# An attention and FFN layer in fp32: head stacks as float32r, two heads per 128 partitions, built by DMA

## The chip, the cores and the metric

The kernel runs on one core of one Trainium2 chip. The metric is the time of one execution on the device, in microseconds (us). Five engines run their own instruction streams and wait for each other through semaphores: TensorE (PE), VectorE (DVE), ScalarE (ACT), GpSimd (POOL) and SyncE (SP), which only issues DMAs here.

## The reference

One sequence of 1024 tokens, width 256, 16 heads of 16 columns; inputs and outputs are fp32.

```
x = x + attn(layernorm(x))
    q, k, v = x Wq^T + bq, x Wk^T + bk, x Wv^T + bv;  q, k = rope(q), rope(k)
    scores = q k^T / 4, causal (-inf above the diagonal), softmax over keys
    out = attn v;  return out Wo^T + bo
x = x + ffn(layernorm(x))          # weights rounded to fp8 (e4m3) and used as fp32
    silu((x gate) * gate_scale) * ((x up) * up_scale), then (... down) * down_scale
```

## The kernel before

**Tiles.** The 1024 tokens are 8 tiles of 128 (t), in 2 chunks of 512 (c). The 16 heads are 4 groups of 4 (g). A *unit* is a (chunk, group): units 0 to 3 are chunk 0, units 4 to 7 chunk 1.

**Front part, per tile.** Layernorm on DVE and POOL, a transpose, Q and K in one fp32 product (`qk`, L1075), V (L1082), biases by DVE (L842, L846), rotary embedding (`rope` on POOL, `rope_cos` and `rope_sum` on DVE). Then the split: an fp32 value is written as three bf16 parts, and six of them (96 rows per head, `STACK = 6 * D`) are laid side by side in `parts` by ACT (`p1`, `p2`, L743 and L749), DVE (`rest` L872, `spread` L880) and POOL (`p3` L673). 32 bf16 transposes per tile (L1094) turn them into one column stack per head, and ACT (L753, 26 times) or DVE (L884, 6 times) copies each group of eight from PSUM into `q_stack` and `k_stack`.

**First pass, per unit: the row maxima.** Each piece is the product of one tile of queries with at most 512 keys for one head (L1107, one PSUM bank), or of two heads in two banks (`far`, L1119, 4 times). DVE takes the maximum: `reduce_max` (L926, L936), or on the diagonal a fused add of a causal mask and maximum (L921, 128 times), which is followed by a short read of its accumulator. There are 188 pieces: 184 of one head, 4 of two. `neg` (L949, L950) makes a unit's negated maxima, high and low part; PE turns them (`shift`, L1125), ACT copies them (L768) and SP writes them by DMA as two more rows of `q_stack`, where `k_stack` has ones. So the exponent's shift is part of the score product.

**Second pass, per unit.** Scores are computed with keys on the partitions, two heads at a time in two banks (L1138), ACT takes the exponential into `probs` (L762), POOL zeroes the upper triangle (L698), and PE multiplies by V and a column of ones, four heads in four groups of 32 columns of the array (`pv`, L1155, fp32). Then copy, turn back, divide (`norm`, L958).

**Back part.** Per tile: turn, project (L1177), residual, second layernorm. Per chunk: 6 steps of gate, up (L1195, float32r, high and low part of x), tanh, product, split (L801, L706), down (L1206), then scale, add and store. The FFN weights are rounded in 14 pieces by DVE and POOL in between.

**What sets the order.** The program is straight-line. `plan_steps` lists every step with its engine, an assumed duration and what it waits for; `Plan.solve` sorts the steps of each engine by readiness and an urgency to which `FAVOUR` adds a number per kind of step, and hands out the eight PSUM banks. A step that needs two banks gets an even-odd pair. Each engine runs its list strictly in order. `MAX_AHEAD = 3` lets three maximum pieces be in flight.

## Time and profile before

| | |
|---|---|
| median of 3 runs | 244.95 us (244.76 to 245.33) |
| the profiled execution | 245.83 us |
| its span, first to last instruction | 244.1 us |
| PE, DVE, ACT, POOL busy | 88%, 79%, 62%, 52% of the span |
| TensorE's mean granted clock | 0.978 of full speed |
| data moved | 7.04 MB |

Busy shares are averages over the whole span. The page's second part shows them in 40 slices of 6.1 us, in tenths:

```profile
PE   7675997789997999899997899999988999999970
DVE  5289699999999899999899999999870235867522
ACT  3216998489578587576654567576759865264420
POOL 3079458254763289964373435556450154364654
PEclk9997999999999799999999999999999999999996
```

A 9 means 90% or more. `PEclk` is the clock granted to TensorE, in tenths. Times that stand in rows are from the start of the span.

### The profile page before, as it was taken

How to read it: one execution, taken by the hardware profiler on the slowest of the kernel's cores; microseconds unless marked ns; L12 is line 12 of the kernel's file. 1: busy time of each engine (PE TensorE's matmuls, PEld its weight loads, DVE VectorE, ACT ScalarE, POOL GpSimd, SP SyncE). 2: the span in 40 equal slices, each digit the busy share in tenths (PEclk: the TensorE clock that was granted, in tenths of full speed). 3: DMA queues.
4: the chain of work that ended last, by engine and by line, in shares of the span. 5: the costliest groups of instructions: out<-in, count | busy, mean ns of one | idle time of the engine just before them, and what ended most of it. 6: DMA issues, size and time to landing. Idle time of an engine off the chain costs nothing.

```text
span 244.1 us, 4568 instructions
## 1 busy us (share of the span) xinstructions
PE 214.7 (88%) x1453; PEld 113.5 (46%) x1453; DVE 193.0 (79%) x562; ACT 150.7 (62%) x225; POOL 126.4 (52%) x157
## 2 busy tenths in 40 slices
PE   7675997789997999899997899999988999999970
PEld 3324785353464353333323333443342348888870
DVE  5289699999999899999899999999870235867522
ACT  3216998489578587576654567576759865264420
POOL 3079458254763289964373435556450154364654
PEclk9997999999999799999999999999999999999996
DMA  5960000000200002001201001000000000000202
GB/s 166 214 159 0 3 1 3 0 1 5 66 1 1 3 7 62 0 1 36 62 4 38 0 21 24 24 21 24 21 1 3 0 0 5 0 0 3 86 0 86
DMA packets 10121, 7.04 MB, mean 29 GB/s; under 512 B 4243, under 2 KB 9939, under 8 KB 10099
## 3 DMA queue, kind: packets, MB, share of 16 engines
q1 hardware_dynamic: 9682, 6.43, 9.3%
q10 hardware_dynamic: 416, 0.33, 0.4%
q8 instruction: 12, 0.20, 0.3%
q14 instruction: 11, 0.08, 0.1%
HBM read 5.58 MB, written 1.05 MB: 27 GB/s over the span
## 4 chain that ended last, share of the span: by engine, by line
PE 55%; DVE 20%; issue 9%; ACT 5%; POOL 4%; DMA 2%; SPq 2%; POOLq 1%; DVEq 0%; ACTq 0%
PE ps L1155 12%; PE ps L1195 9%; PE ps L1138 9%; PE ps L1107 8%; DVE max_junk L921 7%; PE ps L1094 4%; DVE maxes L926 4%; PE ps L1206 4%; PE ps L1177 3%; PE ps L1075 2%; DMA x_sb<-in_L_attn_x_dram 2%; ACT probs L762 2%; DVE maxes L936 2%; DVE rest L872 1%; ACT q_stack L753 1%
## 5 line engine op out<-in xcount | busy, mean ns | idle before, releaser
L762 ACT ACTIVATE probs<-ps 128x1024 f32<-128x1024 f32 (+3 forms) x96 | 74.2, 811 | 32.8 <-PE ps L1138 30.4
L921 DVE CUSTOM_DVE_ANT_0 max_junk<-ps,causal_sb 128x128 bf16<-128x128 f32 (+3 forms) x128 | 58.5, 480 | 1.2 <-PE ps L1107 0.9
L1107 PE MATMUL ps<-k_stack,q_stack 96*128 96x512 bf16 (+3 forms) x184 | 51.3, 331 | 4.6 <-DVE maxes L926 2.0
L1138 PE MATMUL ps<-q_stack,k_stack 98*128 98x512 bf16 (+3 forms) x192 | 45.3, 328 | 4.2 <-DVE maxes L921 1.7
L1155 PE MATMUL ps<-probs,v_ones 128*32 128x512 f32 (+3 forms) x384 | 41.4, 504 | 0.4 <-POOL probs L698 0.3
L698 POOL TENSOR_SCALAR_AFFINE_SELECT probs<-probs 128x512 f32<-128x512 f32 x32 | 20.6, 644 | 37.9 <-ACT probs L762 37.7
L926 DVE TENSOR_REDUCE maxes<-ps 128x1 f32<-128x512 f32 x56 | 38.2, 683 | 2.4 <-PE ps L1107 2.4
L1107 PEld LDWEIGHTS ps<-k_stack,q_stack 96*128 96x128 bf16 x184 | 15.9, 97 | 40.7 <-DVE maxes L921 17.2
L1138 PEld LDWEIGHTS ps<-q_stack,k_stack 98*128 98x128 bf16 x192 | 15.7, 98 | 26.0 <-ACT probs L762 9.1
L706 POOL TENSOR_TENSOR fl<-fuse,fh 128x512 fp32r<-128x512 f32 x12 | 15.5, 1300 | 12.4 <-ACT fh L801 12.4
L997 DVE SCALAR_TENSOR_TENSOR gated<-tanh_sb,ps 128x512 f32<-128x512 f32 x12 | 8.2, 687 | 16.0 <-ACT tanh_sb L795 16.0
L681 POOL TENSOR_TENSOR w_raw<-w_raw,w_exp 128x384 f32<-128x384 f32 (+1 forms) x14 | 12.5, 890 | 15.2 <-DVE w_exp L897 15.2
L673 POOL TENSOR_TENSOR parts<-rest,parts 128x256 bf16<-128x256 f32 x16 | 11.4, 736 | 15.4 <-ACT parts L749 15.4
L1094 PE MATMUL ps<-ident_bf,parts 128*96 128x128 bf16 x256 | 18.6, 229 | 0.3 <-POOL parts L673 0.3
L1094 PEld LDWEIGHTS ps<-ident_bf,parts 128*96 128x96 bf16 x256 | 17.4, 131 | 2.7 <-issue 1.3
L1075 PE MATMUL ps<-w_t,xn_t 128*128 128x512 f32 x32 | 15.3, 605 | 1.0 <-ACT xn_t L734 0.6
L667 POOL TENSOR_TENSOR qk_sin<-qk,sin_sb 128x256 f32<-128x256 f32 x16 | 15.2, 969 | 0.2
L1155 PEld LDWEIGHTS ps<-probs,v_ones 128*32 128x32 f32 x384 | 7.8, 108 | 16.0 <-issue 13.0
L753 ACT COPY k_stack<-ps 96x1024 bf16<-96x1024 bf16 x15 | 15.0, 1014 | 0.0
L801 ACT CAST fh<-fuse 128x512 fp32r<-128x512 f32 x12 | 7.4, 620 | 10.2 <-PE ps L1206 8.5
L1206 PE MATMUL ps<-w_down,fh 128*128 128x256 f32 x48 | 12.1, 287 | 1.3 <-POOL fl L706 1.3
L683 POOL TENSOR_TENSOR w_raw<-w_raw,w_exp 128x384 f32<-128x384 f32 (+1 forms) x14 | 12.6, 899 | 1.1
(97 smaller groups left out, 380.7 us busy)
## 6 DMA issues: line engine op xcount, KB each, us to landing
out_dram<-out_sb SPq DMA_DIRECT2D x4, 256.0 KB, 2.1
w_raw<-in_L_ffn_gate_w_dram SPq DMA_DIRECT2D x4, 192.0 KB, 2.4
w_raw<-in_L_ffn_up_w_dram SPq DMA_DIRECT2D x4, 192.0 KB, 2.4
w_raw<-in_L_ffn_down_w_dram SPq DMA_DIRECT2D x6, 128.0 KB, 2.1
x_sb<-in_L_attn_x_dram SPq DMA_DIRECT2D x1, 512.0 KB, 3.8
x_sb<-in_L_attn_x_dram SPq DMA_DIRECT2D x2, 128.0 KB, 3.2
w_in<-in_L_attn_Wq_dram SPq DMA_DIRECT2D x1, 256.0 KB, 3.5
w_in<-in_L_attn_Wk_dram ACTq DMA_DIRECT2D x1, 256.0 KB, 3.9
```

Source lines behind the costliest of these rows:

```text
L698: nc.gpsimd.affine_select(out=block_, in_=block_, compare_op=ALU.is_ge, fill=0.0, base=0, pattern=[[0, G], [1, P]], channel_multiplier=-1) ...
L753: nc.scalar.copy(*stack_copy(n)).then_inc(stack_act, 1)
L762: nc.scalar.activation(probs[:, k % 2, 2 * pair:2 * pair + 2, q0:C], ps[:, b0:b1 + 1:b1 - b0, q0:C], ACT.Exp, scale=SCALE).then_inc(exp_do ...
L921: nc.vector.tensor_tensor_reduce(out=max_junk[:, k % 4, 0:w], in0=ps[:, bank, 0:w], in1=causal_sb[:, C - w:C], scale=1.0, scalar=-3.0e38, ...
L926: nc.vector.reduce_max(maxes[:, u % 2, k0 // C, col:col + 1], ps[:, bank, 0:w], AX.X).then_inc(max_taken, 1)
L1075: last = nc.tensor.matmul(ps[:, bank[0], :], xn_t[:, n % 4, k, :], w_t[:, k, 0:2 * E], start=(k == 0), stop=(k == EK - 1))
L1094: last = nc.tensor.transpose(o[:, h * P:(h + 1) * P], parts[:, t % 2, 8 * b + h, :, :].rearrange("p b d -> p (b d)"), ident_bf[:, :])
L1107: nc.tensor.matmul(ps[:, bank[0], 0:w], q_stack[0:STACK, g * G + h, t * P:(t + 1) * P], k_stack[0:STACK, g * G + h, k0:k0 + w], start=True ...
L1138: last = nc.tensor.matmul(ps[:, bank[i], q0:C], k_stack[0:ROWS, h, j * P:(j + 1) * P], q_stack[0:ROWS, h, c * C + q0:(c + 1) * C], start=T ...
L1155: last = nc.tensor.matmul(ps[32 * h:32 * h + 32, o, q0:C], v_ones[:, j, g * G + h, :], probs[:, k % 2, h, q0:C], start=(j == 0), stop=(j = ...
L1195: last = nc.tensor.matmul(ps[:, bank[0], :], w[:, k, it * P:(it + 1) * P], xs[:, k, :], start=(k == 0 and a == 0), stop=(k == EK - 1 and a ...
L1206: last = nc.tensor.matmul(ps[:, o[i // 2], (i % 2) * E:(i % 2 + 1) * E], fs[:, n % 2, i * P:(i + 1) * P], w_down[:, it, :], start=(it == 0 ...
```

## The change

**The stacks.** `q_stack` and `k_stack` become float32r. A value is split in a float32r high part and a low part, and three blocks of 16 rows make a head's stack (48 rows, 50 with the two shift rows): high, high, low for queries against high, low, high for keys. Two heads share the 128 partitions: even heads at partition 0, odd heads at 64. They are built in this way: `rope_sum` writes its result with the heads innermost, four fp32 transposes turn a tile (`turn_rot`), ACT casts it out of PSUM (`high`), DVE subtracts (`low`), and DMAs from `rot_high` and `rot_low` write the blocks, 12 per segment of tiles (tiles 0, 1, 2 to 3, 4 to 7). `p1`, `rest`, `spread`, `p2`, `p3`, the 256 bf16 transposes and the stack copies are gone.

**The maxima.** Every piece now holds two or four heads in two banks; there are 80 pieces (6 per unit of chunk 0, 14 per unit of chunk 1), in which the same 73,728 columns are reduced by plain `reduce_max`. On the diagonal PE first writes the causal mask into the two banks (identity times a bf16 mask) and accumulates the scores on it. Two pieces may be in flight.

**Loads and biases.** x comes ahead of the tables, Wv is issued by ACT, the tables come in halves, and the three attention biases are loaded as one row and spread over the partitions by a product with ones (`spread`, `bias_copy`).

**The order.** All assumed durations and the whole `FAVOUR` table are new, with eight numbers per kind where there were two; so every engine's list is laid anew. `mask_bf`'s cast, `norm` in two halves and the head order of `attn_s` follow from the rest.

```diff
...
-    'max': (-10000, -3000), 'mean': (300, -3000), 'mean2': (20000, 1000), 'neg': (20000, 20000),
...
+    'max': (5000, 0, 1000, 10000, 0, -480, 1780, -300), 'mean': (20000, -300, 5000, 5000, 5000, -300, -5625, 0),
...
-STACKS_BY_DVE = [1, 4, 8, 15, 20, 25]
+SEGMENTS = [(0, 1), (1, 2), (2, 4), (4, 8)]
+KEYS_BY_ACT = [0, 1]
...
-MAX_AHEAD = 3
+MAX_AHEAD = 2
...
-                for h in range(G):
-                    for k0 in range(0, (t + 1) * P, C):
-                        w = min(C, (t + 1) * P - k0)
-                        if k0 or (t, h // 2) not in self.far[u]:
-                            self.pieces[u].append((h, t, k0, w, k0 + w == (t + 1) * P))
+                for k0 in range(0, c * C, C):
+                    self.pieces[u] += [(t, i, 1, k0, C, False) for i in range(G // 2)]
+                w = (t + 1) * P - c * C
+                ni = G // 2 if w * (G // 2) <= C else 1
+                self.pieces[u] += [(t, i, ni, c * C, w, True) for i in range(0, G // 2, ni)]
...
+        p.add(("turn_rot", t), "tensor", 437.0, [("rope_sum", t)], banks=1)
+        p.add(("high", t), "scalar", 482.0, [("turn_rot", t)] + [(side, segment_of(t - TC)) for side in ("stack_q", "stack_k") if t >= TC])
+        p.add(("low", t), "vector", 599.0, [("high", t)], frees=("turn_rot", t))
+        for s in [s for s, (_, t1) in enumerate(SEGMENTS) if t1 == t + 1]:
+            p.add(("stack_q", s), "sync", 2700.0, [("low", t)], late=1900.0)
+            p.add(("stack_k", s), "scalar" if s in KEYS_BY_ACT else "sync", 2800.0, [("low", t)], late=1900.0)
...
-            p.add(("max", u, m), "tensor", w / 2.4 + 3.0,
-                  [*stacks[:4 * (t + 1)], flat(pieces, first_piece, n - 1, "max"),
-                   flat(pieces, first_piece, n - MAX_AHEAD, "taken")], banks=1)
...
+            p.add(("max", u, m), "tensor", MAX_NS[ni, w, diagonal],
+                  [*[(side, s) for side in ("stack_q", "stack_k") for s in range(segment_of(t) + 1)], flat(pieces, first_piece, n - 1, "max"),
+                   flat(pieces, first_piece, n - MAX_AHEAD, "taken")], banks=2)
...
-    STACK = 6 * D
+    STACK = 3 * D
...
-        q_stack = sb("q_stack", [P, H, S], bf16)
-        k_stack = sb("k_stack", [P, H, S], bf16)
+        q_stack = sb("q_stack", [P, H // 2, S], fp32r)
+        k_stack = sb("k_stack", [P, H // 2, S], fp32r)
...
+        def load_stack(engine, side, n):
+            stack = (q_stack, k_stack)[side]
+            t0, t1 = SEGMENTS[n]
+            o = t0 % TC * P
+            engine.wait_ge(low_ready, t1)
+            for f in range(2):
+                for i, rot in enumerate(((rot_high, rot_high, rot_low), (rot_high, rot_low, rot_high))[side]):
+                    row = HALF * f + i * D
+                    engine.dma_start(stack[row:row + D, :, t0 * P:t1 * P].bitcast(fp32),
+                                     rot[:, 2 * side + f, o:o + (t1 - t0) * P].bitcast(fp32)).then_inc(stack_in[n], 16)
+        def head(g, h):
+            return H // 2 * (h % 2) + (g * G + h) // 2
+        def half(stack, g, h, rows):
+            return stack[HALF * (h % 2):HALF * (h % 2) + rows, (g * G + h) // 2, :]
...
             load_x(0)
             load_w(0)
             load_x(1)
-            load_bias(0)
-            load_bias(1)
-            load_w(2)
             load_x(2)
+            load_rope(0)
             load_x(3)
+            load_rope(1)
+            sp.dma_start(causal_sb[:, :], causal[:, C - P:C]).then_inc(mask_in, 16)
             sp.dma_start(bo_bc[:, :], bo.rearrange("(a n) -> a n", a=1).to_broadcast([P, E])).then_inc(bo_in, 16)
...
+                    for b in range(2):
+                        sp.dma_start(q_stack[HALF * b + STACK:HALF * b + ROWS, 2 * g:2 * g + 2, c * C:(c + 1) * C].bitcast(fp32),
+                                     max_rows[b:2 * G:2, n % 2, :].bitcast(fp32)).then_inc(shift_in[n], 16)
...
+            act.dma_start(w_in[:, 2, :, :], Wv.rearrange("(b p) e -> p b e", p=P)).then_inc(qkv_w_in[2], 16)
+            for i, b in enumerate((bq, bk, bv)):
+                act.dma_start(bias_row[:, i * E:(i + 1) * E], b.rearrange("(a n) -> a n", a=1)).then_inc(bias_in, 16)
...
+                elif kind == "high":
+                    act.wait_ge(rot_turned, n + 1)
+                    if n >= TC:
+                        act.wait_ge(stack_in[segment_of(n - TC)], 12 * 16)
+                    nc.scalar.copy(parts_of(n, rot_high), turned(n)).then_inc(high_ready, 1)
...
-                    nc.vector.tensor_tensor(qk_rot[:, n % 2, :], qk_cos[:, n % 2, :], qk_sin[:, n % 2, :],
+                        dve.wait_ge(rot_turned, n - 1)
+                    nc.vector.tensor_tensor(qk_rot[:, n % 2, :].rearrange("p (b d h) -> p b h d", b=4, d=D),
+                                            qk_cos[:, n % 2, :].rearrange("p (b h d) -> p b h d", b=4, d=D),
...
+                elif kind == "low":
+                    dve.wait_ge(high_ready, n + 1)
+                    nc.vector.tensor_tensor(parts_of(n, rot_low), turned(n), parts_of(n, rot_high).bitcast(fp32),
+                                            ALU.subtract).then_inc(low_ready, 1)
...
-                    if diagonal:
-                        nc.vector.tensor_tensor_reduce(
-                            out=max_junk[:, k % 4, 0:w], in0=ps[:, bank, 0:w], in1=causal_sb[:, C - w:C],
-                            scale=1.0, scalar=-3.0e38, op0=ALU.add, op1=ALU.max,
-                            accum_out=maxes[:, u % 2, k0 // C, col:col + 1]).then_inc(max_taken, 1)
...
+                    nc.vector.reduce_max(maxes[:, u % 2, k0 // C, col:col + 2 * ni].rearrange("p (i b) -> p b i", b=2),
+                                         ps[:, bank:bank + 2, 0:ni * w].rearrange("p b (i w) -> p b i w", i=ni),
+                                         AX.X).then_inc(max_taken, 1)
...
+                elif kind == "spread":
+                    pe.wait_ge(pairs_set, 1)
+                    pe.wait_ge(bias_in, 48)
+                    for o, w in ((0, C), (C, 3 * E - C)):
+                        last = nc.tensor.matmul(ps[:, bank[o // C], 0:w], ones_rows[0:1, 0:P].bitcast(fp32), bias_row[:, o:o + w], start=True, stop=True)
+                    last.then_inc(bias_spread, 1)
...
+                elif kind == "turn_rot":
+                    pe.wait_ge(rope_done, n + 1)
+                    for b in range(4):
+                        last = nc.tensor.transpose(ps[:, bank[0], b * P:(b + 1) * P], qk_rot[:, n % 2, b * P:(b + 1) * P], ident_sb[:, :])
+                    last.then_inc(rot_turned, 1)
...
-                    for h in range(8):
-                        last = nc.tensor.transpose(o[:, h * P:(h + 1) * P],
-                                                   parts[:, t % 2, 8 * b + h, :, :].rearrange("p b d -> p (b d)"),
-                                                   ident_bf[:, :])
-                    last.then_inc(stack_turned, 1)
...
-                    nc.tensor.matmul(ps[:, bank[0], 0:w], q_stack[0:STACK, g * G + h, t * P:(t + 1) * P],
-                                     k_stack[0:STACK, g * G + h, k0:k0 + w], start=True, stop=True).then_inc(max_scored, 1)
...
+                    if diagonal:
+                        for o in bank:
+                            nc.tensor.matmul(ps[:, o, 0:ni * w].rearrange("p (i w) -> p i w", i=ni)[:, :, w - P:w],
+                                             ident_bf[:, :], mask_bf[:, 0:ni, :], start=True, stop=False,
+                                             skip_group_check=True)
+                    for i in range(ni):
+                        for a in range(2):
+                            h = 2 * (i0 + i) + a
+                            last = nc.tensor.matmul(ps[:, bank[a], i * w:(i + 1) * w],
+                                                    half(q_stack, g, h, STACK)[:, t * P:(t + 1) * P],
+                                                    half(k_stack, g, h, STACK)[:, k0:k0 + w],
+                                                    start=not diagonal, stop=True, skip_group_check=diagonal)
+                    last.then_inc(max_scored, 1)
...
+                        h = 2 * pair + i
+                        last = nc.tensor.matmul(ps[:, bank[i], q0:C], half(k_stack, g, h, ROWS)[:, j * P:(j + 1) * P],
+                                                half(q_stack, g, h, ROWS)[:, c * C + q0:(c + 1) * C], start=True, stop=True)
...
```

Where instructions moved, three places (PE names: `parts` and `qk_rot` are what is turned, `k_stack,q_stack` a maximum piece, `q_stack,k_stack` a score, `probs,v_ones` a pv).

**PE, first stacks to first maximum pieces.** Before:

```order
L1082 MATMUL ps<-w_t,xn_t 128x256 x2
L1094 MATMUL ps<-ident_bf,parts 96x128 x32
L1082 MATMUL ps<-w_t,xn_t 128x256 x4
L1068 MATMUL ps<-ident_sb,xn 128x128 x2
L1094 MATMUL ps<-ident_bf,parts 96x128 x8
L1075 MATMUL ps<-w_t,xn_t 128x512 x2
L1094 MATMUL ps<-ident_bf,parts 96x128 x56
L1107 MATMUL ps<-k_stack,q_stack 128x128 x3
```

The same place now:

```order
L1094 MATMUL ps<-w_t,xn_t 128x256 x2
L1100 MATMUL ps<-ident_sb,qk_rot 128x128 x4
L1094 MATMUL ps<-w_t,xn_t 128x256 x2
L1113 MATMUL ps<-mask_bf,ident_bf 128x256 x2
L1119 MATMUL ps<-k_stack,q_stack 128x128 x4
L1080 MATMUL ps<-ident_sb,xn 128x128 x2
L1087 MATMUL ps<-w_t,xn_t 128x512 x2
```

96 bf16 transposes stood before the first piece; now three groups of four fp32 transposes do, and the first piece is one of four heads.

**SP, behind the opening loads.** `rot_high` and `rot_low` are the split parts, `max_rows` the shift rows of a unit. Before, the shift rows followed the ones directly:

```order
L605 DMA up_col<-in_L_ffn_up_scale_dram 128x6x1
L609 DMA k_stack<-ones_row 2x16x1024
L625 DMA q_stack<-max_rows 1x4x512 x4
L617 DMA w_raw<-in_L_ffn_gate_w_dram 128x384 x2
L625 DMA q_stack<-max_rows 1x4x512 x4
```

Now, around the first unit's shift rows (the rows ahead of these are the query stacks of tiles 0 and 1, six DMAs each):

```order
L602 DMA q_stack<-rot_low 16x8x256
L602 DMA k_stack<-rot_high 16x8x256
L602 DMA k_stack<-rot_low 16x8x256
L602 DMA k_stack<-rot_high 16x8x256 x2
L602 DMA k_stack<-rot_low 16x8x256
L602 DMA k_stack<-rot_high 16x8x256
L666 DMA q_stack<-max_rows 2x2x512 x2
L602 DMA k_stack<-rot_high 16x8x512
L602 DMA k_stack<-rot_low 16x8x512
```

36 stack DMAs came into SP's queue; the twelve of tiles 4 to 7 stand between the first unit's shift rows and the second's. The other twelve, the key stacks of tiles 0 and 1, stand in ACT's queue.

**PE, around the last unit's shift (four transposes of `neg_max`).** Before:

```order
L1138 MATMUL ps<-q_stack,k_stack 128x128 x4
L1183 MATMUL ps<-ident_sb,xn 128x128 x2
L1170 MATMUL ps<-ident_sb,attn_s 128x128 x2
L1161 MATMUL ps<-ident_sb,o_sb 128x128 x4
L1125 MATMUL ps<-ident_bf,neg_max 8x128 x4
L1155 MATMUL ps<-probs,v_ones 32x256 x4
L1177 MATMUL ps<-wo_t,attn_t 128x256 x2
L1155 MATMUL ps<-probs,v_ones 32x128 x4
L1161 MATMUL ps<-ident_sb,o_sb 128x128 x4
L1138 MATMUL ps<-q_stack,k_stack 128x512 x4
```

Now:

```order
L1141 MATMUL ps<-q_stack,k_stack 128x384 x2
L1186 MATMUL ps<-ident_sb,xn 128x128 x2
L1127 MATMUL ps<-ident_sb,neg_max 8x128 x4
L1141 MATMUL ps<-q_stack,k_stack 128x256 x2
L1159 MATMUL ps<-probs,v_ones 32x512 x4
L1141 MATMUL ps<-q_stack,k_stack 128x256 x2
L1159 MATMUL ps<-probs,v_ones 32x384 x4
L1141 MATMUL ps<-q_stack,k_stack 128x128 x2
```

Of unit 6 all scores stood ahead of the last shift and two pv behind it; now four narrow score pairs and four pv stand behind it. One projection more than before has been issued by then (four tiles, not three).

## Rows read from the trace of the kernel before

**Rows 1.** The page's first part: busy time of each engine.

```profile
PE 214.7 (88%) x1453; PEld 113.5 (46%) x1453; DVE 193.0 (79%) x562; ACT 150.7 (62%) x225; POOL 126.4 (52%) x157
```

**Rows 2.** By stage: stretch, length; PE, PEld, DVE, ACT, POOL busy; clock, DMA share, GB/s.

```profile
0.00:48.60 48.60, 37.43 (x235) 22.96 (x235) 37.11 (x97) 28.59 (x45) 25.48 (x35) 0.96 0.26 68
48.60:85.10 36.50, 32.56 (x254) 16.95 (x254) 35.21 (x136) 27.61 (x41) 18.40 (x23) 0.95 0.04 13
85.10:178.00 92.90, 87.46 (x610) 34.05 (x610) 89.77 (x265) 61.47 (x89) 54.87 (x72) 1.00 0.08 23
178.00:199.60 21.60, 19.89 (x130) 8.44 (x130) 6.96 (x19) 16.88 (x24) 5.60 (x8) 1.00 0.00 1
199.60:233.70 34.10, 34.10 (x205) 28.42 (x204) 22.35 (x48) 14.93 (x29) 17.10 (x16) 1.00 0.05 17
```

**Rows 3.** Timeline (start, length): negated maxima of units 0, 3, 7; first, last exponentials.

```profile
48.03 0.59 DVE L950 SCALAR_TENSOR_TENSOR neg_max<-maxes,neg_max 128x16 bf16<-128x16 f32 x1
84.91 0.18 DVE L950 SCALAR_TENSOR_TENSOR neg_max<-maxes,neg_max 128x16 bf16<-128x16 f32 x1
177.84 0.17 DVE L950 SCALAR_TENSOR_TENSOR neg_max<-max_all,neg_max 128x16 bf16<-128x16 f32 x1
...
53.87 1.05 ACT L762 ACTIVATE probs<-ps 128x1024 f32<-128x1024 f32 x1
198.98 0.66 ACT L762 ACTIVATE probs<-ps 128x256 f32<-128x256 f32 x2 [0.31 <-PE ps L1138]
```

**Rows 4.** Waits of DVE: total us, times, longest.

```profile
DVE stats L821 <- DMA x_sb<-in_L_attn_x_dram: 4.1, 1, 4.1
```

**Rows 5.** Groups on DVE: count, busy us, mean ns of one, idle before.

```profile
L926 DVE TENSOR_REDUCE maxes<-ps 128x1 f32<-128x512 f32 x56 | 38.2, 683 | 2.4 <-PE ps L1107 2.4
L921 DVE CUSTOM_DVE_ANT_0 max_junk<-ps,causal_sb 128x128 bf16<-128x128 f32 (+3 forms) x128 | 58.5, 480 | 1.2 <-PE ps L1107 0.9
L936 DVE TENSOR_REDUCE maxes<-ps 128x2 f32<-128x1024 f32 x4 | 4.8, 1210 | 0.0
L872 DVE TENSOR_TENSOR rest<-qk_rot,parts 128x256 f32<-128x256 f32 x16 | 8.7, 583 | 0.9 <-ACT parts L743 0.8
L880 DVE COPY parts<-parts 128x512 bf16<-128x512 bf16 x6 | 2.1, 388 | 0.0
L884 DVE COPY q_stack<-ps 96x1024 bf16<-96x1024 bf16 x5 | 3.4, 678 | 0.0
L842 DVE TENSOR_TENSOR qk<-ps,bias_bc 128x512 f32<-128x512 f32 x8 | 5.5, 684 | 1.2 <-PE ps L1075 1.2
```

**Rows 6.** Timeline of DVE: two maxima of 512 columns in a row.

```profile
149.68 0.68 DVE L926 TENSOR_REDUCE maxes<-ps 128x1 f32<-128x512 f32 x1
150.29 0.68 DVE L921 CUSTOM_DVE_ANT_0 max_junk<-ps,causal_sb 128x512 bf16<-128x512 f32 x1
```

**Rows 7.** PE: the group of bf16 transposes; then timeline, scores, pv, scores.

```profile
L1094 PE MATMUL ps<-ident_bf,parts 128*96 128x128 bf16 x256 | 18.6, 229 | 0.3 <-POOL parts L673 0.3
...
185.90 1.04 PE L1138 MATMUL ps<-q_stack,k_stack 98*128 98x512 bf16 x4
186.87 1.06 PE L1155 MATMUL ps<-probs,v_ones 128*32 128x512 f32 x8
187.86 0.61 PE L1138 MATMUL ps<-q_stack,k_stack 98*128 98x512 bf16 x2
```

**Rows 8.** Timeline: unit 0's shift rows copied, written by DMA, used; the ones' DMA.

```profile
12.88 1.50 SPq L609 DMA_DIRECT2D k_stack<-ones_row  x1
...
49.19 0.57 ACT L768 COPY max_rows<-ps 8x512 bf16<-8x512 bf16 x1 [1.97 <-PE ps L1125]
49.79 1.26 SPq L625 DMA_DIRECT2D q_stack<-max_rows  x2
52.40 0.13 PEld L1138 LDWEIGHTS ps<-q_stack,k_stack 98*128 98x128 bf16 x2
```

**Rows 9.** Waits of PE's weight loads, 85 to 178 us.

```profile
PEld ps L1155 <- issue: 9.3, 28, 0.4
```

520 lines of the change are left out of this document (231 added, 289 removed), and 7 rows, old and new, of the table FAVOUR.

## The prediction, made before the changed kernel ran

> **What bounds the kernel now.** I read the page's busy line first: PE 88%, DVE 79%, ACT 62% [rows 1]. Averages hide stages, so next came the stretches between the marks that DVE itself sets, the negated maxima of units 0, 3 and 7 [rows 2, 3]. The reader is to see three regimes. Up to 48.6 us DVE is busy 37.1, the rest is waiting for loads and first results. From 48.6 to 178.0 DVE is busy 35.2 of 36.5 and 89.8 of 92.9 us: it is the bound, with PE close behind (87.5 of 92.9). From 178.0 on DVE drops to a third and PE takes over (19.9 of 21.6, then 34.1 of 34.1). Each unit's exponentials need that unit's maxima, so the last unit's maxima at 178.0 gate the tail of 66.1 us. The time is therefore: when DVE ends the last maxima, plus that tail. What the change takes from ACT and POOL is beside the path, as long as their results come in time.
>
> **DVE: the maxima.** Instructions follow each other in a step that is shorter than their length: two of 512 columns start 0.61 us apart and last 0.68 [rows 6]. I take length less 0.08 us as the step. Before: 128 fused ones at 480 ns are 61.4, less 10.2, 51.2 us; 56 plain at 683 are 38.2, less 4.5, 33.8; four of 1024 at 1210, less 0.3, 4.5 [rows 5]. Sum 89.5. Now the same 73,728 columns go in 80 instructions: 8 of 512 columns, 16 of 768, 56 of 1024. From 512 (0.603) and 1024 (1.13) a column costs 1.03 ns, so 768 costs 0.87, and the sum is 4.8 + 13.9 + 63.3 = 82.0. Gain 7.5 us. The columns are the cost; merging only saves overheads.
>
> **DVE: the split.** Gone are 16 of `rest` (0.50 step, 8.0 us), 6 of `spread` (0.31, 1.9) and 6 stack copies (0.60, 3.6) [rows 5]: 13.5 us. New are 8 of `low`, which like L842 read 512 columns of PSUM and one SBUF operand: 0.60, 4.8 us. Halving `norm` adds an overhead of about 0.08, 8 times, 0.6 us. `rope_sum` now writes with a stride; no row shows that. I bound it by nothing and by one 512-column step more (0.60) 8 times, 4.8 us, and take nothing, since the same fp32 elements are read and written. Net gain 8.1 us.
>
> **The opening.** DVE waits 4.1 us for the third tile of x [rows 4], which now comes ahead of the tables and the spread biases. It doesn't get all of that back, as the first Q and K product ends at about the same time, and DVE now waits there, behind the statistics of a tile of the last x load. I take 1.5 us (bounds 0 and 3). The `spread` product is new on PE, but stands where the warm-up products did.
>
> **The stack DMAs.** This is the wait that the change adds: a maximum piece now needs `low`, then 6 or 12 DMAs, each of which reads what `low` wrote. Two shift DMAs took 1.26 us to issue, and the product that needs them starts 1.35 us after that [rows 8]. By 0.63 us each, twelve are 7.6 us plus 1.4. Queued behind them on SP is the first unit's shift (before tiles 4 to 7) or the second's (behind them); on ACT, the x transposes' copies behind the keys of tiles 0 and 1. For tiles 2 and 3 the cover is what DVE does between `low` of tile 3 and the first piece of tile 2, by the order some 14 instructions, 8 us. So 1 us is bare; if issuing cost little it would be nothing, at the 1.50 us of the ones' DMA [rows 8] 11 us. The row nearest in kind is the shift's: I take 1 us. Tiles 4 to 7 are needed only when chunk 0's maxima are done, 20 us later, and are covered even at 1.50.
>
> **PE.** The 256 bf16 transposes go (18.6 us busy [rows 7]), 32 fp32 ones come. Two score products of one pair take 0.485 us of PE now (four in 0.97) [rows 7]. In the new form the heads of a pair lie on partitions 0 and 64 and write different banks. Whether they run side by side is the open price: the trace shows it only for columns. The pv, four heads in four column groups, takes 0.99 us for 512 columns in fp32, eight instructions [rows 7]; one after the other, at half of 0.485 each, eight products of 512 columns would be 1.9 us. If row groups do the same, a pair costs about half of 0.485 plus a switch, some 0.3; if not, 0.485. Between the negated maxima of units 3 and 7 there are 63 score pairs and 56 maximum pieces. Side by side, PE's load there falls from 87.5 by about 63 x 0.15 + 32 x 0.15 = 14 us, and the masks of 24 diagonal pieces take back some 0.25 each, 6: near 79. The stretch is still about 88 long for DVE: chunk 1's maxima cost 64 us before (16 fused at 0.40 and 14 plain at 0.60 a unit, and a far one) and 59 now; the other gains fall ahead of it. So PE stays below DVE. One after the other it is near 94, and PE is the bound.
>
> What else the PE rows show: weight loads of the pv wait 9.3 us in 28 times for nothing the trace names [rows 9], 0.33 us each, whenever the array goes from 128-column to 32-column work. TensorEngine Tiling in the Trainium skill (Overview, Tiling Modes, Key Properties) says that tiles work in parallel, but that changing the tiling mode drains TensorE. The trace agrees for columns by those two rows; no row shows rows of the array. By the first half of the rule the sum is the forecast, by the second it is rival one, for the new order goes between full-height masks, half-height pairs and pv at nearly every step.
>
> **Banks.** A maximum piece now holds a pair of banks; so do scores, and pv holds one bank of a fourth pair nearly always. Three pairs serve both streams. A piece of 1024 columns holds its pair for PE's 0.5, DVE's 1.13 and two hand-overs, nearly 2 us, against DVE's step of about 1.45 per piece with its other work: 1.3 pairs, and scores need the like. It fits with little slack: I take 1 us lost, bounds 0 and 8.
>
> **Tail.** 16 exponentials stood behind the last shift, now 20; the four more are narrow and run in the time that the shift itself needs, some 5 us (48.6 to 53.87 for unit 0 [rows 3]). PE has two pv more (about 1.2 us), one projection with its transposes less (about 1.3), and 16 pairs cheaper by 0.15, 2.4. I take 2 us off the tail's 66.1.
>
> **Sum.** Last maxima at 178.0 - 7.5 - 8.1 - 1.5 + 1 + 1 = 162.9; plus 64.1 gives a span of 227.0. Around the span lie 1.7 us (245.83 against 244.1), so 228.7 profiled; the median shown is 0.9 below the profiled run: 227.8 us.
>
> **Rivals.**
> *One: pairs run one after the other, or every switch of the array costs.* PE is then the bound between unit 3's and unit 7's maxima: 94 where DVE has 88, 6 us; some 40 of the 0.33 us loads more than before would be 13; I take 8 in the middle, and the tail gets back nothing (2 us). 227.8 + 10 = 238. For it: the loads that wait at each pv, more switches, and fp32r weights; against it: the columns' own concurrency. Only a part of this may come true, 232 to 235.
> *Two: banks and strict order starve DVE.* DVE waits after most of the 80 pieces for 0.1 us, in all 8: 235. For it: two pieces in flight instead of three, and pairs instead of single banks; against it: the two are worth 2.3 us of DVE work, where three were worth 1.8.
> *Three: more is gained.* PE, relieved, lets the scores run ahead, so the tail starts with less left, and the opening gives 3: 222.
> *Four: slower than before.* One mechanism: the SBUF-to-SBUF DMAs are slow to issue, on the path of the first maxima. Beyond 0.63 us a DMA, twelve for tiles 2 and 3 cost 12 us for each further us, and the four sets before them, in the same queue, delay them too once a set outlasts a tile's work. At the ones' 1.50 us that is 11 us, 238; it decides only from 2.1 us a DMA, 17 us. Nothing in the trace is that dear.
> *Five: no change*, by one and two together: 245.
> That the change doesn't do what it says can be only as in one.
>
> **Chances.** Forecast 0.50, one 0.20, two 0.12, three 0.11, four (slower) 0.05, five (same) 0.02. The measurement can't tell less than 0.2% from no change. The range takes in three and the most of one and two: 220.5 to 238. Faster 0.93, same 0.02, slower 0.05.
>
> **What would show it.** Right: DVE over 90% busy from unit 0's to unit 7's maxima, these at 160 to 165 us, 80 reduces with a mean near 1.1 us; pairs of scores in 0.3 us; PE under 85% in that stretch. Wrong in the DMA step: the first maxima later than 50 us with DVE waiting for a stack. Wrong in the PE step: pairs at 0.45 us, and DVE idle in front of maxima with PE named. Wrong in the banks: PE's weight loads waiting for maxima or exponentials while DVE waits for PE. Wrong in the tail: over 66 us from the last maxima to the end.

## The result: slower, 272 us instead of 245, and the profile after

The changed kernel takes 272.19 us (median of 4 runs, 268.70 to 281.33); the kernel before took 244.91 beside it (244.76 to 245.33). The ratio of comparable runs is 1.102, 95% interval 1.093 to 1.111. Executions of one kernel differ with the clock that they get, so a ratio compares only those within 1.5% of their kernel's fastest; the profiled one, 1.7% above it, had the mean clock 0.864, the one of 271.20 us 0.865. The forecast was 227.8, with a range up to 238. The profiled execution has 273.18 us and a span of 271.4.

The page of the changed kernel: busy time of each engine, and the span in 40 slices of 6.8 us (PE's busy tenths, its granted clock in tenths, the DMA engines' share, GB/s).

```profile
PE 230.1 (85%) x1329; PEld 119.2 (44%) x1329; DVE 183.7 (68%) x314; ACT 116.2 (43%) x177; POOL 115.8 (43%) x141
...
PE   7995695598980098999999999999999999999981
...
PEclk9999799577597559577557999999999999999998
DMA  7819969201999900011011001010000000001102
GB/s 206 187 23 119 103 94 121 24 0 40 123 121 123 127 0 5 29 31 30 2 31 29 29 24 39 21 45 0 4 0 5 0 0 2 0 0 41 40 0 77
```

Against [rows 1]: every engine but PE does less, as the change meant, and PE does 15 us more with 124 instructions fewer. The clock line says how: between 47 and 149 us it stands at half in many slices (0.50 is the lower of its two levels, 1.2 GHz, and 1.00 the upper, 2.4 GHz). The DMA lines show two stretches, 20 to 47 and 65 to 94 us, in which the 16 engines are full for most of the time and move only 94 to 127 GB/s; that is the stack data (12.84 MB moved in all, 7.04 before).

The stages, cut where each unit's negated maxima end (columns as in [rows 2]; the last row is the whole tail), and those marks in the timeline:

```profile
0.00:61.20 61.20, 47.09 (x185) 26.27 (x185) 43.67 (x79) 11.80 (x24) 31.00 (x39) 0.89 0.69 97
61.20:102.00 40.80, 25.60 (x150) 11.41 (x150) 21.64 (x26) 12.02 (x17) 6.57 (x10) 0.67 0.73 89
102.00:201.20 99.20, 95.32 (x618) 40.21 (x614) 85.93 (x144) 56.04 (x76) 50.60 (x64) 0.85 0.08 22
201.20:271.40 70.20, 62.10 (x382) 41.32 (x382) 32.46 (x70) 36.34 (x61) 27.66 (x28) 0.98 0.05 16
```

```profile
61.01 0.18 DVE L956 SCALAR_TENSOR_TENSOR neg_max<-maxes,neg_max 128x16 fp32r<-128x16 f32 x1
...
101.85 0.17 DVE L956 SCALAR_TENSOR_TENSOR neg_max<-maxes,neg_max 128x16 fp32r<-128x16 f32 x1
...
201.04 0.17 DVE L956 SCALAR_TENSOR_TENSOR neg_max<-max_all,neg_max 128x16 fp32r<-128x16 f32 x1
```

Each stretch is longer than its partner in [rows 2, 3]: 61.2 us to unit 0's maxima instead of 48.6, 40.8 to unit 3's instead of 36.5, 99.2 to unit 7's instead of 92.9, and a tail of 70.2 instead of 66.1: 12.6 + 4.3 + 6.3 + 4.1 = 27.3 us. DVE is no longer the bound anywhere: it is busy 21.6 of 40.8 and 85.9 of 99.2 us.

What PE waited for (total us, times, longest):

```profile
PE ps L1141 <- DMA q_stack<-max_rows: 13.9, 1, 13.9
PE ps L1113 <- DMA k_stack<-rot_high: 9.1, 2, 5.3
PE ps L1100 <- DVE qk_rot L903: 3.2, 5, 1.2
```

And the queue behind the first of these, on SyncE, with the product that waited:

```profile
65.59 0.59 SPq L602 DMA_DIRECT2D k_stack<-rot_high  x1
...
72.86 0.62 SPq L602 DMA_DIRECT2D q_stack<-rot_low  x1
75.68 1.34 SPq L666 DMA_DIRECT2D q_stack<-max_rows  x2
...
94.32 0.79 PE L1141 MATMUL ps<-q_stack,k_stack 50*128 50x512 f32 x2 [13.87 <-DMA q_stack<-max_rows]
```

A stack transfer takes 0.6 us to issue, just as [rows 8] had it for the shift. But the shift rows of unit 1, 16 KB, issued at 75.68, are used at 94.32: they stand behind 3 MB that was issued from 65.6 to 73.5 us. No row of the kernel before had a transfer with that much ahead of it.

### The profile page after: what moved, and what is told of

Its sections match the earlier page's. It is cut to its first block, busy times and chain, and to the rows that moved or that the text cites. A ratio compares the mean times of both kernels' runs of the same rounds, so it can differ in the third digit from the quotient of the medians.

```text
span 271.4 us, 4002 instructions
## 1 busy us (share of the span) xinstructions
PE 230.1 (85%) x1329; PEld 119.2 (44%) x1329; DVE 183.7 (68%) x314; ACT 116.2 (43%) x177; POOL 115.8 (43%) x141
## 2 busy tenths in 40 slices
DMA packets 16605, 12.84 MB, mean 47 GB/s; under 512 B 4967, under 2 KB 14954, under 8 KB 16586
## 3 DMA queue, kind: packets, MB, share of 16 engines
HBM read 4.99 MB, written 1.05 MB: 22 GB/s over the span
## 4 chain that ended last, share of the span: by engine, by line
PE 53%; DVE 17%; DMA 13%; issue 7%; POOL 3%; SPq 3%; ACTq 2%; ACT 1%; POOLq 0%; DVEq 0%
PE ps L1159 11%; PE ps L1141 9%; PE ps L1119 9%; PE ps L1198 9%; DVE maxes L942 9%; DMA q_stack<-max_rows 7%; DMA k_stack<-rot_high 5%; PE ps L1113 3%; SPq L602 2%; PE ps L1209 2%; PE ps L1087 2%; PE ps L1180 1%; PE ps L1127 1%; POOL fl L740 1%; DMA probs<-in_L_attn_bv_dram 1%
## 5 line engine op out<-in xcount | busy, mean ns | idle before, releaser
L942 DVE TENSOR_REDUCE maxes<-ps 128x2 f32<-128x1024 f32 (+2 forms) x80 | 88.2, 1112 | 39.9 <-PE ps L1119 39.5
L1141 PE MATMUL ps<-q_stack,k_stack 50*128 50x512 f32 (+3 forms) x192 | 43.6, 453 | 15.3 <-DMA q_stack<-max_rows 13.9
L1159 PE MATMUL ps<-probs,v_ones 128*32 128x512 f32 (+3 forms) x384 | 47.3, 570 | 0.2 <-ACT probs L797 0.2
L1119 PE MATMUL ps<-k_stack,q_stack 48*128 48x512 f32 (+3 forms) x192 | 44.6, 489 | 1.5 <-DVE maxes L942 1.5
L1141 PEld LDWEIGHTS ps<-q_stack,k_stack 50*128 50x128 f32 x192 | 21.4, 215 | 43.3 <-issue 26.7
L1119 PEld LDWEIGHTS ps<-k_stack,q_stack 48*128 48x128 f32 x192 | 20.2, 218 | 23.5 <-issue 12.7
L1113 PE MATMUL ps<-mask_bf,ident_bf 128*128 128x128 bf16 (+1 forms) x96 | 17.6, 273 | 10.4 <-DMA k_stack<-rot_high 9.1
L1113 PEld LDWEIGHTS ps<-mask_bf,ident_bf 128*128 128x128 bf16 x96 | 6.5, 103 | 26.2 <-issue 17.6
L1007 DVE SCALAR_TENSOR_TENSOR gated<-tanh_sb,ps 128x512 f32<-128x512 f32 x12 | 8.2, 687 | 12.7 <-ACT tanh_sb L830 12.6
L1017 DVE SCALAR_TENSOR_TENSOR fuse<-gated,half_gu,ps 128x512 f32<-128x512 f32 x12 | 9.0, 746 | 5.9 <-PE ps L1198 5.6
L779 ACT COPY xn_t<-ps 128x256 f32<-128x256 f32 x8 | 3.0, 374 | 20.9 <-PE ps L1080 13.9
L1209 PE MATMUL ps<-w_down,fl 128*128 128x256 f32 x48 | 11.9, 281 | 0.0
```

Of the source, the lines that this page charges most:

```text
L942: nc.vector.reduce_max(maxes[:, u % 2, k0 // C, col:col + 2 * ni].rearrange("p (i b) -> p b i", b=2), ps[:, bank:bank + 2, 0:ni * w].rearr ...
L1113: nc.tensor.matmul(ps[:, o, 0:ni * w].rearrange("p (i w) -> p i w", i=ni)[:, :, w - P:w], ident_bf[:, :], mask_bf[:, 0:ni, :], start=True, ...
L1119: last = nc.tensor.matmul(ps[:, bank[a], i * w:(i + 1) * w], half(q_stack, g, h, STACK)[:, t * P:(t + 1) * P], half(k_stack, g, h, STACK)[ ...
L1141: last = nc.tensor.matmul(ps[:, bank[i], q0:C], half(k_stack, g, h, ROWS)[:, j * P:(j + 1) * P], half(q_stack, g, h, ROWS)[:, c * C + q0:( ...
L1159: last = nc.tensor.matmul(ps[o32:o32 + 32, o, q0:C], v_ones[:, j, head(g, h), :], probs[:, k % 2, h, q0:C], start=(j == 0), stop=(j == TC ...
L1209: last = nc.tensor.matmul(ps[:, o[i // 2], (i % 2) * E:(i % 2 + 1) * E], fs[:, n % 2, i * P:(i + 1) * P], w_down[:, it, :], start=(it == 0 ...
```

## The first four runs: transfers, and a clock that does not follow

Theory one was now that the transfers' own time on the DMA engines had been mis-sized; theory two that PE's work in the new form, with its clock, costs by itself. (The edits are shown shortened: `a <- b` is an instruction or transfer that writes `a` from `b`, and `...` stands for what is left out.)

**thin.** Bytes taken away, the issues kept.

```diff
-stack[row:row + D, :, t0 * P:t1 * P]  <-  rot[:, 2 * side + f, ...]
+stack[row:row + (D // 4 if t0 else D), :, t0 * P:t1 * P]  <-  rot[0:(P // 4 if t0 else P), 2 * side + f, ...]
...
-half(q_stack, g, h, STACK)[:, t * P:(t + 1) * P], half(k_stack, g, h, STACK)[:, k0:k0 + w]
+half(q_stack, g, h, STACK)[:, 0:P], half(k_stack, g, h, STACK)[:, 0:P]        # the keys read w // P times
```

> Only tile 0's stack transfers move all of their data; the 36 transfers of tiles 1 to 7 are still issued, but each moves 4 of its 16 dimensions (a quarter of the bytes), and the maxima and scores of every tile read tile 0's columns. So issue cost and order are as they were, and 2.8 us of every 3.8 us of stack transfer are gone. Theory one, the transfers' own time on the DMA engines (about 6.3 MB at 120 GB/s, some 50 us) is what was mis-sized: unit 0's maxima end at 48 to 53 us instead of 61, PE's waits for the stacks of tiles 2 and 3 (5.3 us) and for the shift row of unit 1 (13.9 us) shrink under 3 us each, the granted clock stays over 0.95 on average, and the time is 232 to 242 us. Theory two, the PE work itself (row-group pairs, masks, array switches, and a clock that falls with that kind of work) is what costs: the waits go all the same, but the clock still falls and the time stays at 252 to 260 us.

Measured: 254.03 us, ratio 1.036 (1.031 to 1.041). The waits fell (3.8 us for stacks, 2.2 for the shift row) and unit 0 to unit 3 took 27.8 us instead of 40.8, as theory one said, though unit 0's maxima ended at 56.6 us and not at 48 to 53. But the mean clock was 0.889, unit 3 to unit 7 still took 97.4 us, and the time is in theory two's range. So the transfers are worth some 18 us, and the forecast would be missed without them too.

**no47.** Tiles 4 to 7 not transferred.

```diff
-            for f in range(2):
+            for f in range(2 if t0 < TC else 0):
...
-half(q_stack, g, h, STACK)[:, t * P:(t + 1) * P], half(k_stack, g, h, STACK)[:, k0:k0 + w]
+half(q_stack, g, h, STACK)[:, t % TC * P:(t % TC + 1) * P], half(k_stack, g, h, STACK)[:, 0:w]
```

> The 12 stack transfers of tiles 4 to 7 (about half of all stack bytes) are left out; maxima and scores of the second chunk read tiles 0 to 3 instead. Theory one, that unit 1's shift row queued behind these 3 MB: its transfer lands about 2 us after its issue instead of 17.8, unit 0's maxima still end at 60 to 62 us, unit 3's at 84 to 90 instead of 102, and the time is 250 to 258 us. Theory two, that PE's work and clock set the pace by themselves: the wait of 13.9 us goes but comes back as slower work, and the time is 264 to 270 us.

Measured: 262.43 us, between the two. The wait for unit 1's shift is gone and unit 0 to unit 3 took 25.2 us, 15.6 less. Two things hide that in the total: in this execution unit 0's maxima ended at 65.9 us, 4.7 later than in the profile of the changed kernel, and unit 3 to unit 7 took 100.1. (The opening of this form varies: shiftact, below, has the same instructions up to there as the changed kernel, and its unit 0 ended at 66.1 us instead of 61.2.)

**shiftact.** The other queue.

```diff
 # ScalarE, behind its copy of unit 1's maxima
+act.wait_ge(shift_copied, 2)
+act.dma_start(q_stack[...], max_rows[b:2 * G:2, 1, :])   # both halves; no longer on SyncE
```

> The two small transfers of unit 1's shift rows are issued by ScalarE right behind its copy instead of by SyncE behind the 12 stack transfers of tiles 4 to 7. If the 17.8 us came from the order of issue and the ring of SyncE's queue: they land in 2 to 4 us, the wait of 13.9 us goes, and the time is 254 to 260 us. If the 16 DMA engines themselves are full of stack data for whichever queue asks (they were busy at 1.0 of their time from 68 to 94 us): the wait stays over 9 us and the time is 266 to 272 us.

Measured: 273.01 us; PE still waits 9.8 us at once for these rows. The wait lies with the engines that move the data, more than with the queue that asks.

**warm.** PE kept at work in the waits.

```diff
+WARM_IN = {("max", 0, 0): 12, ("max", 0, 2): 22, ("score", 1, 0): 56}
...
+for _ in range(WARM_IN.get(step, 0)):
+    matmul(ps[:, bank[0], :], warm[:, 0:P], warm[:, :])       # 128 rows, 512 columns, bf16
```

> 90 bf16 matmuls of 512 columns on zeros are put into three places where PE stood waiting for transfers (12 ahead of the first maxima, 22 ahead of tile 2's, 56 ahead of unit 1's first score), each in the bank that its step holds anyway. Nothing else changes. If the clock fell because of the waits and that made the work behind them dear: the mean granted clock rises from 0.864 to over 0.93 and the time falls to 258 to 264 us. If the clock falls with the kind or the density of the work (it fell at 109 and 126 us too, with PE over 65% busy): it stays under 0.92 and the time at 266 us or more.

Measured: 270.34 us, mean clock 0.896: the rival's numbers. The clock no longer fell in the filled waits, but stood at 0.50 from 93 to 132 us, with PE busy 38.65 of 39 us. Waiting is not what keeps it down.

## The parts by themselves

**bench.**

> A program of its own; it computes nothing of the reference (its output is the input) and measures parts alone. TensorE: seven kinds of work, each after 8 us of idle, then 36 dense bf16 matmuls of 128 rows and 512 columns, then the same kind again. Kinds: pairs of 48-row fp32r matmuls in two row groups; the same two in one row group; 96-row fp32r; 96-row bf16; pairs with two bf16 mask matmuls of 128 columns ahead; the fp32 attend-to-values form (128 rows, 32 columns of the array); and a mix of these as in the kernel. Theory A (the granted clock falls with the kind of work): with pairs, masked pairs or the mix it stays at or falls back to 0.5 while PE is busy all the time, and with bf96 and rows96 it rises to 1.0 and stays. Theory B (it falls only with waits): every kind is at 1.0 within 5 us of its start and stays there. A pair in two row groups at full clock should step by 0.35 us and two matmuls in one row group by 0.44 to 0.49. SyncE: transfers alone. By the bytes theory a 64 KB transfer from on-chip memory to 16 partitions takes 2 us alone, twelve of them in a burst come at 100 to 120 GB/s, 256 KB ones at 125, and the same bytes from HBM or to 128 partitions at 180 GB/s or more; if 16 destination partitions have nothing to do with it, the 128-partition form is as slow.

Stretches of the bench (columns: PE, PEld, DVE, POOL busy; clock, DMA share, GB/s). In order: 48-row products in one row group, from idle, and again after dense work; 96-row products from idle; pairs behind masks from idle, and after dense work; last, transfers of 256 KB to 16 neighbouring partitions, and to all 128.

```profile
55.58:81.50 25.92, 25.92 (x60) 19.49 (x62) 0.00 (x0) 0.00 (x0) 0.50 0.59 200
90.75:113.40 22.65, 22.65 (x61) 17.00 (x60) 0.00 (x0) 0.00 (x0) 0.58 0.00 1
122.35:139.20 16.85, 16.85 (x60) 13.48 (x62) 0.00 (x0) 0.00 (x0) 0.81 0.00 0
214.09:241.50 27.41, 27.41 (x104) 10.93 (x106) 0.00 (x0) 0.00 (x0) 0.50 0.00 1
251.07:267.85 16.78, 16.78 (x104) 7.68 (x102) 0.00 (x0) 0.00 (x0) 1.00 0.00 1
...
24.00:44.00 20.00, 19.84 (x144) 13.75 (x144) 0.00 (x0) 0.00 (x0) 1.00 1.08 119
62.00:70.00 8.00, 8.00 (x20) 6.11 (x20) 0.00 (x0) 0.00 (x0) 0.50 1.02 381
```

PE is busy all the time in each of the first five, and the clock differs. With 48 rows in one group it stays at 0.50 for 26 us; after dense work it falls back within 4 us and stays there. The same number of 96-row products brings it up. Pairs behind masks have two states: from idle 26 of them stay at 0.50 for 27 us (1.05 us each), and after dense work they stay at 1.00 (0.65 each). So theory A holds for one row group and for masked pairs from idle; for the mix theory B held, it was at full clock some 6 us after idle. The plain pairs, first in the program, read 1.00 throughout, though their first 20 products took 4.35 us and the 60 behind them 7.5.

The bench also prices a pair at full clock. Back to back, 40 pairs took 9.36 us, 0.234 each: the row groups do run side by side. Behind a mask a pair takes 0.43, hardly less than two 96-row products of the same type in a row (0.466, from 60 in 13.98 us), as here in the same trace:

```profile
251.07 0.50 PE L114 MATMUL ps<-xr 48*128 48x512 f32 x2
251.50 0.29 PE L114 MATMUL ps<-xb 128*128 128x128 bf16 x2
251.72 0.50 PE L114 MATMUL ps<-xr 48*128 48x512 f32 x2
```

For the transfers: 12 of 256 KB to 16 neighbouring partitions moved at 119 GB/s, the same bytes to 128 partitions at 381.

**samerows.** Both heads in one row group.

```diff
-return stack[HALF * (h % 2):HALF * (h % 2) + rows, ...]
+return stack[0:rows, ...]
```

> Both heads of a pair read rows 0 to 49 of the stacks, so the two matmuls of a pair run in the same row group, one after the other (the second head's data is then that of the first); masks, order and transfers are as they were. If the pairing only saves PE time, 192 pairs lose 0.08 to 0.13 us each at full clock, PE is the bound, and the time rises by 5 to 15 us, to 276 to 285. If the pairing is also what lets the clock fall, the mean granted clock rises from 0.864 to over 0.93 and the time stays at or falls under 268 us.

Measured: 349.46 us, ratio 1.423, clock 0.704. Neither number was right: the loss is 77 us, not 15, and the clock fell further. With 48 rows of a pair in use at a time and not 96, PE was at 0.51 from 100 to 250 us, busy 149.3 of 150. The pairing does not let the clock fall; it is what partly holds it.

**nomask.**

```diff
-if diagonal:
+if False:
...
-start=not diagonal
+start=True
```

> The 96 mask matmuls ahead of the diagonal maxima are left out (the maxima then take in what the mask would have hidden). Their step is 0.31 to 0.37 us a pair at full clock, 48 pairs, about 16 us of PE time with the array's switch from 128 rows to pairs in it. If PE bounds the middle stage: 10 to 16 us less, 254 to 260 us. If DVE's maxima bound it: under 4 us less, 266 us or more.

Measured: 269.23 us, ratio 1.097 (1.090 to 1.103) against the changed kernel's 1.102: no difference that can be told. It is the number of the theory in which DVE bounds, but DVE did not bound (85.9 of 99.2 us), so the number doesn't bear that theory out. The mean clock was 0.844 to 0.860 in its five runs, against 0.839 to 0.875; whether the masks, 128-row products, help to hold it can't be told from that.

**before48.** The question turned to the kernel before: the same matmuls, at the same columns, with half of their rows.

```diff
-q_stack[0:STACK, ...], k_stack[0:STACK, ...]        # 96 rows; scores 98
+q_stack[0:STACK // 2, ...], k_stack[0:STACK // 2, ...]
```

> The kernel before, with its maxima and scores reading rows 0 to 47 of the stacks instead of 96 and 98 (half of the contraction is left out, the shift too). Nothing else changes, and a matmul's own length doesn't depend on its rows. If the number of array rows that a product uses is what brings the granted clock down: the mean clock falls from 0.98 to under 0.90 and the time rises to 262 us or more. If the clock falls only with waits, or with row groups: 245 us, clock over 0.96.

Measured: 322.1 us beside 245.18. The four runs lie far apart, 298.8 us with a mean clock of 0.78 and 320.4 to 327.6 with 0.70 to 0.72, and the shortest is still 22% over. The clock of the kernel before, in its profile above, is at 7 tenths or more in all slices but the last, and its mean was 0.97 to 0.99 in the seven runs beside this one. Of this one (the run of 320.4 us):

```profile
PEclk9979979799855555555555555555555699999999
...
76.00:200.00 124.00, 122.12 (x512) 40.22 (x512) 78.20 (x225) 53.39 (x71) 44.26 (x55) 0.54 0.05 13
```

No row group is new, no instruction is added, none has other columns, and PE loses half of its clock for some 160 us. How many rows of the array a product uses decides here. This is the plainest run of the study.

**bench2.** Which partitions a transfer writes.

> A program of its own that computes nothing of the reference. SyncE: bursts of six transfers from on-chip memory, 256 KB each, to 16 partitions that lie next to each other (as in the changed kernel), 2, 3, 4 and 8 apart, then 64 KB ones 3 apart and next to each other, then SyncE and ScalarE each three of 256 KB at once, first to the same partitions, then to different halves. If the 120 GB/s comes from 16 neighbouring partitions lying behind few ports (the first bench moved 381 GB/s to 128 partitions): 120 GB/s next to each other, about 200 two and four apart, 300 or more eight apart, 130 to 190 three apart; the two halves at once over 200. If it comes from the count of partitions or from the descriptors: 120 in all of them. TensorE: mixes from idle and after dense work. kernel_mix (two masked pairs, two pairs, one attend-to-values product set) as in the changed kernel at units 4 and 5; mix_64 the same with 64 rows a head; mix_dense the same with two dense bf16 products; before_mix (eight 96-row bf16 products, one set); bf96_apart. If array rows in use decide whether the clock comes back: kernel_mix stays at 0.5 from idle for its whole 20 us or takes over 12 us, mix_64 and before_mix are at 1.0 within 6 us. If pairs in row groups as such hinder it: mix_64 behaves as kernel_mix.

Stretches inside the bursts (columns as in the first bench; the rate is the last): partitions next to each other, two apart, three, four, eight, and two queues on the same partitions.

```profile
7.00:15.00 8.00, 0.00 (x0) 0.00 (x0) 5.83 (x3) 0.00 (x0) 1.00 1.07 142
21.00:26.00 5.00, 5.00 (x30) 1.65 (x32) 0.00 (x0) 0.00 (x0) 1.00 1.08 219
30.00:38.00 8.00, 8.00 (x59) 2.77 (x60) 0.00 (x0) 0.00 (x0) 1.00 1.08 140
43.00:48.00 5.00, 5.00 (x34) 2.13 (x31) 0.00 (x0) 0.00 (x0) 1.00 1.08 215
53.00:58.00 5.00, 5.00 (x40) 1.81 (x40) 0.00 (x0) 0.00 (x0) 1.00 1.07 206
73.00:85.00 12.00, 12.00 (x82) 4.16 (x80) 0.00 (x0) 0.00 (x0) 0.91 1.09 116
```

So it is the place of the partitions: 142 GB/s next to each other, 219 and 215 two and four apart. Eight apart brought 206, not the 300 expected, and three apart nothing here. Two queues hardly move more than one (116 on the same partitions, 147 to 160 on different halves, where over 200 was expected). SBUF — State Buffer in the Trainium skill (Door 1: The DMA port swizzle) states the rule that I should have weighed: four neighbouring partitions share a port, 16 reach 4 of the 16 ports, and it gives 104 GB/s for them and 189 for 32. The traces agree, with 119 to 142 for 16 neighbours and 219 and 215 where 8 ports are reached. Eight apart reaches 8 ports as well by the same section's table, so 206 fits it, and the 300 that I expected was a misreading. Three apart reaches 8 too, but three of the 16 partitions on the fullest, where it is two for two apart and four for neighbours; if the fullest port sets the pace, 219 x 2/3 is 146, an estimate from that section of the Trainium skill, and 140 was measured.

On PE's side the mixes from idle (kernel_mix, mix_64, mix_dense, before_mix) all ran at full clock within 10 us; that does not tell 48 rows from 64, and what I had written for the rows' theory, that kernel_mix stays low, did not come true. So rows alone don't decide in every mix. One kind stayed low: 96-row pairs with one narrow 32-column product between them stood at 0.50 for 30 us, PE busy throughout. By this run, changes of the array's form can hold the clock down too.

**warm46.**

```diff
...
+           **{("max", u, m): 1 for u in range(1, 6) for m in range(6 if u < 4 else 14)}}
```

> As the run with 90 dense matmuls in the three waits, with one dense bf16 matmul of 512 columns more ahead of each of the 46 maximum pieces of units 1 to 5 (10 us of PE at full clock, on the bounding engine). If the low clock of units 1 to 5 is what costs: mean clock over 0.95 and 256 to 264 us in spite of the added work. If it is not: 276 us or more.

Measured: 267.86 us and a clock of 0.963. The clock came, but less time than expected (256 to 264 us): unit 3 to unit 6 took 70.3 us against 76.4, but unit 0 to unit 3, where the transfers bind, 43.1 against 40.8.

**spread3.**

```diff
-row = HALF * f + i * D;   stack[row:row + D, ...]
+row = HALF * f + i;       stack[row:row + 3 * D - 2:3, ...]
```

> The changed kernel, with the rows of each head's stack ordered so that each stack transfer writes 16 partitions three apart, not next to each other (row 3d + part instead of 16 part + d); bytes, count and order of transfers are as they were. If neighbouring partitions are what holds the transfers to 120 GB/s: the rate between 65 and 90 us rises to 140 GB/s or more, unit 1's shift row lands 2 to 5 us earlier, and the time is 262 to 268 us. If not: 120 GB/s and 269 to 273 us.

Measured: 259.26 us (255.82 to 264.07), ratio of comparable runs 1.044; the rate was 146 to 156 GB/s in the three fullest slices, where it had been 121 to 127, and unit 0's maxima ended at 53.7 us. One line gave back 13 us, more than expected. (The benches had 140 for this form and 119 and 142 for neighbours; why the kernel gained and the second bench did not isn't shown.)

## How far the causes reach

Seven more kernels put the edits together.

**requeue.**

```diff
+row, step = HALF * f + (i if i < 2 else 2 * D), 2 if i < 2 else 1       # blocks 0 and 1 interleaved
...
+todo.remove(("stack_q", 3)); todo.insert(todo.index(("shift_in", 1)) + 1, ("stack_q", 3))
```

> The changed kernel with two edits to its stack transfers. Blocks 0 and 1 of a head's rows are interleaved, so that their transfers write 16 partitions two apart (the bench moved 212 to 268 GB/s in that form, 140 next to each other); and SyncE issues the 6 query transfers of tiles 4 to 7 behind unit 1's shift rows, not ahead of them. If the transfers' own time is the larger part of the loss: unit 0's maxima end at 51 to 54 us, the wait for unit 1's shift row (9.5 us in the run with rows three apart) is under 3 us, and the time is 248 to 254 us. If the work behind the waits takes the time back: 256 us or more.

Measured: 255.90 us (1.040), unit 0 at 53.7, no wait for the shift row left, unit 0 to unit 3 in 31.3 us. The transfers' theory was right by place, and the time stands at the border of the two: 16 of the 27 us are back. What took the rest is the clock: 0.52 from unit 0 to unit 3 and 0.82 to unit 7, in rows shown below beside those of rows64b.

**requeue46.** The dense products of warm46 on top, 18 instead of 90 in the waits.

> As requeue, with 18 dense bf16 matmuls ahead of the first maxima and tile 2's, and one ahead of each of the 46 maximum pieces of units 1 to 5 (10 us of PE at full clock). In requeue PE was at 0.52 of its clock and busy 30.4 of 31.3 us between the maxima of units 0 and 3, DVE only 22.0, and at 0.82 up to unit 7. If the low clock is what bounds these stretches: the mean clock rises from 0.85 to over 0.94, the first stretch takes 24 to 29 us, the second 92 to 96, and the time is 244 to 252 us. If full-clock PE work (masks, switches, pairs that don't overlap) bounds them as much: 254 us or more.

Measured: 250.65 us, 1.014 (1.006 to 1.022), clock 0.977: 5 us less for 64 products more, some 14 us of PE at 0.215 each, as the clock's theory had it. (Unit 0 to unit 3 took 30.0 us, where 24 to 29 was expected: PE was busy only 23.4 of them.)

**requeue46nm.** The same without masks.

> As requeue46, without the 96 mask matmuls (the maxima then take in what the mask would hide). With the clock held up, this is what the masks and the array's switches for them are worth: 48 times 0.22 to 0.30 us, 11 to 14 us of PE. If PE bounds: 5 to 12 us less than requeue46. If DVE does: under 2 us less.

Measured: 251.32 (246.67 to 255.37), no gain. But without the masks the clock was at 0.91 to 0.92 in three of the four runs; the one at 0.97 took 246.67, beside 247.25 to 251.88 of requeue46. So what the masks cost at full clock isn't settled; it was not the 5 to 12 us that a PE bound would have given.

**plain.** rope_sum without a stride: Q's and K's columns are put in the order (block, dimension, head) in the weights' copies.

```diff
-qk_rot.rearrange("p (b d h) -> p b h d")  <-  qk_cos.rearrange("p (b h d) -> p b h d") + ...
+qk_rot[:, n % 2, :]  <-  qk_cos[:, n % 2, :] + qk_sin[:, n % 2, :]
```

> As requeue, and the columns of Q and K are put in the order (block, dimension, head) once, when the weights are copied, so that rope_sum writes without a stride. Its 8 instructions took 1357 ns each with the stride and 773 in the kernel before: 4.7 us of DVE ahead of unit 0's maxima. If that sets the end there: 3 to 5 us less than requeue. If the stacks' transfers or PE do: within 1.5 us of requeue.

Measured: 256.52 us (252.54 to 261.03) beside requeue's 255.90: nothing, though the instruction fell to 862 ns. Its unit 0 ended at 56.4 us, later than requeue's; what set the opening in that run isn't shown.

**plain_warm.**

> As plain, with the 90 dense bf16 matmuls of the earlier run in the places where PE waits for transfers. If the clock that falls in these waits is still worth something: 1 to 4 us less than plain and a mean clock over 0.93. If the waits are so short now that the added matmuls (19 us at full clock) outlast them: 3 to 10 us more.

Measured: 263.83 us (256.74 to 269.10). The 56 products ahead of unit 1's first score stand where there is no wait any more; the rival's case.

**plain46.** plain and requeue46 together, in 9 runs.

> All four edits together: interleaved rows, the queries of tiles 4 to 7 behind unit 1's shift, rope_sum without a stride, and the dense matmuls that hold the clock. If the stride is on the path once the clock is up: 2 to 5 us less than requeue46 (250.65), 245 to 249 us. If not: 249 to 252. Under 244 would beat the kernel before; neither theory gives that, as the tail still takes 70 us instead of 66.

Measured: 246.91 us, ratio 1.007 (1.004 to 1.010), in the median 3.7 less than requeue46. That is the stride theory's number, but not shown: single runs of the two overlap (246.19 to 252.71, and 247.25 to 251.88), and so do the ratios, requeue46's being 1.014 (1.006 to 1.022). It is the best form found and still behind the kernel before.

**rows64b.** The array filled.

```diff
-for i, rot in enumerate(((rot_high, rot_high, rot_low), (rot_high, rot_low, rot_high))[side]):
+for i, rot in enumerate(((rot_high, rot_high, rot_low, rot_low), (rot_high, rot_low, rot_high, rot_low))[side]):
...
-half(q_stack, g, h, STACK), half(k_stack, g, h, STACK)        # scores: ROWS
+half(q_stack, g, h, HALF), half(k_stack, g, h, HALF)
```

> As requeue, with all 64 rows of each half of the array in use instead of 48 and 50: a fourth block (low part against low part) is transferred too, so 16 transfers a segment and a third more bytes; maxima and scores contract 64 rows. The rows of the shift and the ones are left out (the scores are not shifted; the shift's transfers go to a spare tile, with the same waits). If the array rows in use are what holds the clock down in the changed kernel: mean clock over 0.93, PE's stretch from unit 0 to unit 3 at 0.9 or more, and 248 to 256 us in spite of the added transfers. If pairs in row groups hold it down whatever their rows: clock under 0.88 and 257 us or more.

The stretches from unit 0 to unit 3 and to unit 7, of requeue and then of rows64b:

```profile
53.60:84.90 31.30, 30.39 (x150) 13.20 (x150) 21.99 (x27) 12.09 (x17) 6.58 (x10) 0.52 0.64 115
84.90:183.90 99.00, 96.73 (x618) 40.98 (x614) 85.99 (x142) 55.77 (x76) 50.92 (x64) 0.82 0.08 22
```

```profile
56.50:86.50 30.00, 23.13 (x152) 10.85 (x150) 21.63 (x26) 11.72 (x17) 6.15 (x10) 0.76 0.71 155
86.50:180.20 93.70, 89.37 (x618) 38.22 (x614) 85.57 (x144) 55.86 (x76) 51.57 (x65) 0.93 0.08 23
```

Measured: 251.88 us, 1.021 (1.014 to 1.028), with a third more stack bytes to move. The clock rose from 0.52 to 0.76 and from 0.82 to 0.93 with not one product added. That is less than I had asked for: 0.9 from unit 0 to unit 3, and a mean over 0.93, where the profile has 0.917 and the other runs 0.92 to 0.95 (requeue's four: 0.85 to 0.90). With before48 this makes the rows of the array the likeliest cause in the changed kernel too. Its other differences (no shift and no ones in the stacks, all blocks two apart, 222 GB/s at best, and one wait of 5.6 us for the queries) hardly touch the second stretch, where the DMA share is 0.08 in both. (A first form, rows64, with a larger spare tile, did not fit into the on-chip memory and has no time.)

The stretches of each profiled run, in us, with its mean clock. Each is one execution, and the first column alone can differ by 5 us between two of the same instructions:

| | to unit 0 | to unit 3 | to unit 7 | tail | clock |
|---|---|---|---|---|---|
| before | 48.6 | 36.5 | 92.9 | 66.1 | 0.98 |
| changed | 61.2 | 40.8 | 99.2 | 70.2 | 0.86 |
| thin | 56.6 | 27.8 | 97.4 | 70.3 | 0.89 |
| spread3 | 53.7 | 36.7 | 93.1 | 70.3 | 0.90 |
| requeue | 53.7 | 31.3 | 99.0 | 70.2 | 0.85 |
| requeue46 | 56.2 | 30.0 | 93.5 | 70.2 | 0.98 |
| plain46 | 50.7 | 29.3 | 94.2 | 70.3 | 0.98 |
| rows64b | 56.7 | 30.3 | 93.2 | 70.2 | 0.92 |

From 272.2 to 246.9 us: cheaper and better placed transfers 16.3, the clock held 5.3 (net of the products that hold it), and 3.7 for the stride's edit, which the runs don't tell from chance.

## Why the prediction was wrong, step by step

- **What bounded the kernel before** was read rightly, but its second rank was not: PE at 87.5 of 92.9 us [rows 2] was so only at full clock, and I took the 1.00 of the clock column for a constant, without a reason. It was the term without which no sum of PE work could hold.
- **DVE, the maxima** (82.0): right. 80 reductions were busy 88.2 us, less 0.08 each is 81.8; the mean was 1112 ns, and a piece of 768 columns 954 ns less 80, the 0.87 forecast. The gain of 7.5 us in DVE's work is real, and worth nothing, as DVE no longer bound.
- **DVE, the split** (net 8.1): the term mis-sized is `rope_sum`. I bounded its stride by 4.8 us and took nothing; it is 4.7 dearer: eight at 1357 ns, against 773 before and 862 in plain, without the stride. My reason, the same elements read and written, says nothing on the write's stride. How much of it is on the path isn't shown (plain against requeue nothing, plain46 against requeue46 3.7 in the median). `low`, 0.60 forecast, took 0.683 less 0.08.

The groups of DVE in the changed kernel that these two points rest on:

```profile
L942 DVE TENSOR_REDUCE maxes<-ps 128x2 f32<-128x1024 f32 x48 | 58.0, 1219 | 9.7 <-PE ps L1119 9.4
L942 DVE TENSOR_REDUCE maxes<-ps 128x2 f32<-128x768 f32 x16 | 15.2, 954 | 24.7 <-PE ps L1119 24.5
L903 DVE TENSOR_TENSOR qk_rot<-qk_cos,qk_sin 128x512 f32<-128x512 f32 x8 | 10.9, 1357 | 0.1
```

- **The opening** (1.5 gained): the wait for x fell from 4.1 us [rows 4] to 2.1 in the trace, but the time to unit 0's maxima grew by 12.6, and the part that the loads gave can't be told apart from the rest.
- **The stack DMAs** (1 lost): this is the step that failed most. The issue, 0.63 each, was right (0.60 to 0.64). For the landing I took the shift's 1.35 us [rows 8], a transfer of 8 KB a piece, for one of 64 to 256 KB, and priced all of it at 1 us; with the transfers made cheap, thin and requeue got 18 and 16 us back. They landed 6.8 and 7.9 us after the last issue for tile 0 and tiles 2 and 3, and tiles 4 to 7, "covered", lay ahead of unit 1's shift for 13.9 us. I had named that queue ("or the second's (behind them)") and given it no price. By bytes alone I could have had it: 48 transfers are 6.3 MB, and even at the 204 GB/s of the kernel before's first 15 us, its loads, they are 31 us. Rival four looked at the same place and priced the wrong half, the issue.
- **PE** (79 side by side, 94 one after the other, against DVE's 88): wrong, and not only in size. Pairs do overlap, 0.234 us alone, 0.33 to 0.43 in the kernel, where 0.3 was forecast. But the stretch took 99.2 us with PE busy 95.3, since it ran at 0.85 of its clock, and 93.1 to 94.2 where the clock was held. Here it is in requeue46 (columns as in [rows 2]):

```profile
86.20:179.70 93.50, 90.72 (x645) 38.90 (x641) 85.30 (x143) 55.92 (x76) 50.73 (x64) 0.99 0.08 23
```

  Less the 28 dense products in it (6.0 us), PE's own work is near 85 us at full clock, an estimate: midway between the 79 and the 94, and no longer clear of DVE. Two pieces of the timeline of the changed kernel, at the low level and at the full one, show what the clock costs (start, length):

```profile
111.58 0.79 PE L1119 MATMUL ps<-k_stack,q_stack 48*128 48x512 f32 x2
112.28 0.80 PE L1141 MATMUL ps<-q_stack,k_stack 50*128 50x512 f32 x2
113.00 0.40 PE L1113 MATMUL ps<-mask_bf,ident_bf 128*128 128x128 bf16 x2
...
191.47 0.50 PE L1141 MATMUL ps<-q_stack,k_stack 50*128 50x512 f32 x2
191.90 0.29 PE L1113 MATMUL ps<-mask_bf,ident_bf 128*128 128x128 bf16 x2
192.11 0.45 PE L1119 MATMUL ps<-k_stack,q_stack 48*128 48x384 f32 x2
192.40 0.40 PE L1141 MATMUL ps<-q_stack,k_stack 50*128 50x512 f32 x2
192.73 1.06 PE L1159 MATMUL ps<-probs,v_ones 128*32 128x512 f32 x8
```

  A score pair of 512 columns steps by 0.72 us in the first piece, by 0.43 ahead of a mask and 0.33 ahead of a pv in the second. TensorEngine Tiling in the Trainium skill (Key Properties) says both that tiles work in parallel and that changing the mode drains TensorE. The bench agrees with the first, 0.234 us a pair alone; its 0.43 behind a mask is what the second would give, though no row shows the drain itself. TensorE: Matmul & The Clock Gate in the Trainium skill (HAM oscillation) explains a falling clock by idle gaps; in the bench and in before48 it was at half with PE busy 98 to 100%, and the measurement decides.
- **Banks** (1 lost, bounds 0 and 8): with the clock held, DVE waits 6.2 us for pieces between units 3 and 7 in requeue46, which would put this term near its upper bound if the banks are to blame. Whether they are, or PE's load, wasn't tried apart.
- **Tail** (64.1): wrong, 70.2, and 70.2 to 70.3 in every changed row of the table, at a clock of 0.96 to 0.99. From the last maxima to the last exponentials it is 28.3 us now (201.2 to 229.5) and was 21.6 for 16 of them [rows 3]. I let the four more run inside the shift's own 5 us; PE had no such gap, busy all through:

```profile
201.20:229.50 28.30, 28.26 (x181) 13.46 (x182) 8.30 (x21) 21.64 (x34) 8.16 (x10) 1.00 0.01 2
```

  That is 8.4 us of PE more than the 19.89 of [rows 2], mostly by the order: 16 `down` products (2.4 us) and eight more of gate and up (2.2), which the kernel before had behind the exponentials, 16 more pv (1.9) and the scores (1.3). The first two I had not counted. Nor were the pairs cheaper: the scores took 9.0 us for 15,616 columns and 7.7 for 13,312 before, at full clock both times, so the 2.4 us of "16 pairs cheaper by 0.15" is not there. Behind the exponentials 2.6 us are gained (41.9 against 44.5).
- **The rivals.** One had the mechanism of pairs and switches and stopped at 238; two had DVE starved. Nothing I wrote could reach 272: the slower case got 0.05 and decided only from 2.1 us of issue a DMA. Two of the three causes, the ports behind 16 partitions and the rows behind the clock, were in none of the cases.
- **What would show it** worked: "first maxima later than 50 us with DVE waiting for a stack" came true (61.2; it was PE that waited), and so did DVE idle in front of maxima with PE named (39.5 us in all) and the tail over 66.

## What to carry to other kernels

Price a transfer by its bytes and by the partitions that it writes, and price what stands behind it in every queue: 16 neighbouring partitions take 120 to 140 GB/s, two or four apart 215 to 219, and a small transfer behind 3 MB waits most of them out, whichever engine issues it. When a change halves the rows that products use, ask first what that does to the clock: half of the rows took the kernel before from 245 us to 299 at the least and 322 in the median, with not one instruction more. An output stride is priced at its upper bound until a row shows its cost.

## What the runs showed of the chip that I had not expected

- PE busy without a gap and the clock at 0.50: 26 us with 48-row products in one row group, 27 us with masked pairs that came from idle, 30 us with 96-row pairs between narrow products. The same masked pairs stayed at 1.00 when they came from dense work, so one kernel can have both.
- 64 dense products of 0.215 us, most of them in front of work that PE bounds, made the kernel 5 us faster (requeue46 against requeue; ratios 1.014 and 1.040, intervals apart).
- Transfers from on-chip memory to 128 partitions moved 381 GB/s, to 16 partitions 119 to 219 by their distance, with the DMA share at 1.02 to 1.08 in all of them: a full DMA share says nothing on the rate.
- The opening of the changed form differed by 5 us between two executions that share its instructions (unit 0's maxima at 61.2 and 66.1 us), with the clock of the second slice at 0.9 in the one and 0.5 in the other; seven runs of the kernel before lay within 2.6 us as a whole.
